# A pipelined transformer loop on one core: the same parts of a step in another order on every engine

## The diff under test

The same parts are run, each once per unit. Their order in a step differs on TensorE, VectorE, ScalarE and GpSimd, and some run one step later for their unit (the first number after the name): the first score tile, the transpose of k1, the second output projection by its place, and the first and third feed-forward products with their GELUs and gates. The bank lists follow the new order. `hidden` waits for the new W1 at its product 1, which is now the first of a unit, and SyncE reloads W1 one step later.

```diff
 PJ = [("sin_k1", 1), ("vev0", 1), ("vev1", 1), ("sin_q0", 0), ("sin_q1", 0), ("sin_k0", 0)]
-TB = [("evP0", 2), ("evP1", 2), ("ev_q0", 1), ("ev_q1", 1), ("ev_k0", 1), ("ev_k1", 1)]
-SB = [("msk1", 2), ("evO0", 2), ("evO1", 2), ("msk0", 1)]
-F6 = [("add2", 4), ("gat1", 3), ("res", 2)]
-F7 = [("cen", 3), ("fsd", 3), ("norm", 3), ("gat0", 3), ("gat2", 3)]
+TB = [("ev_k1", 2), ("evP0", 2), ("evP1", 2), ("ev_q0", 1), ("ev_q1", 1), ("ev_k0", 1)]
+SB = [("msk0", 2), ("msk1", 2), ("evO0", 2), ("evO1", 2)]
+F6 = [("res", 3), ("add2", 4), ("gat1", 3)]
+F7 = [("gat0", 4), ("gat2", 4), ("cen", 3), ("fsd", 3), ("norm", 3)]
 def vacated(pe, u, banks, own):
...
         reload(st, 0, next_part, "q")
         reload(st, 0, next_part, "k")
+        reload(st, 3, next_w1)
         reload(st, 2, next_wo)
         reload(st, 3, next_w2)
         reload(st, 0, next_part, "v")
         run(values, 1)
-        reload(st, 2, next_w1)
         ahead(st, 3, next_fv)
         ahead(st, 3, next_tab)
...
     def hidden(u, j):
         pe.wait_ge(S["aff"], u.n + 1)
-        if j == 0 and u.b == 0:
+        if j == 1 and u.b == 0:
             pe.wait_ge(S["w1_in"], 16 * u.layer + 16)
         vacated(pe, u, (F7, F6, F7)[j], f"gat{j}")
         m = FFP[j]
...
             if u is not None:
                 part(u, *args)
+        run(scores, 2, 0)
+        run(hidden, 4, 0)
+        run(turn, 2, "k1")
+        run(project, 1, "k1")
+        run(hidden, 4, 2)
         run(scores, 2, 1)
-        run(project, 1, "k1")
-        run(out_proj, 3, 0, False)
+        run(out_proj, 3, 0, True)
+        run(out_proj, 3, 1, False)
+        run(project, 1, "v0")
         run(down, 4)
+        run(project, 1, "v1")
         run(mean, 3)
-        run(project, 1, "v0")
         run(turn_p, 2, 0)
+        run(project, 0, "q0")
+        run(turn_p, 2, 1)
+        run(attend, 2, 0)
+        run(turn, 1, "q0")
         run(variance, 3)
-        run(project, 1, "v1")
+        run(project, 0, "q1")
         run(spread, 3)
-        run(turn_p, 2, 1)
-        run(project, 0, "q0")
-        run(turn, 1, "q0")
-        run(hidden, 3, 0)
-        run(attend, 2, 0)
         run(turn, 1, "q1")
-        run(project, 0, "q1")
         run(attend, 2, 1)
         run(turn, 1, "k0")
-        run(hidden, 3, 2)
+        run(project, 0, "k0")
         run(hidden, 3, 1)
-        run(scores, 1, 0)
-        run(project, 0, "k0")
-        run(turn, 1, "k1")
-        run(out_proj, 2, 1, True)
     pe.wait_ge(S["pads"], 68)
     for l in range(LAYERS):
...
             if u is not None:
                 part(u, *args)
+        run(cosine, 1, "k0")
         run(sine, 1, "k0")
+        run(mask_add, 2, 0)
+        run(gate, 4, 0)
+        run(row_max, 2, 0)
+        run(gate, 4, 1)
+        run(cosine, 1, "k1")
         run(mask_add, 2, 1)
+        run(sine, 1, "k1")
         run(row_max, 2, 1)
+        run(gate, 4, 2)
+        run(residual, 3)
         run(row_sum, 2, 0)
-        run(residual, 3)
-        run(cosine, 1, "k1")
         run(row_inv, 2, 0)
-        run(sine, 1, "k1")
-        run(norm_max, 1, "q")
+        run(add_down, 4)
+        run(row_sum, 2, 1)
+        run(row_inv, 2, 1)
         run(centre, 3)
-        run(row_sum, 2, 1)
-        run(add_down, 4)
-        run(row_inv, 2, 1)
         run(norm_inv, 1, "q")
-        run(rstd, 3)
         run(norm2, 1, "k0")
-        run(normal, 3)
         run(norm2, 1, "k1")
         run(norm_max, 1, "k")
         run(cosine, 0, "q0")
         run(sine, 0, "q0")
         run(norm_inv, 1, "k")
         run(norm2, 0, "q0")
-        run(gate, 3, 0)
+        run(rstd, 3)
+        run(normal, 3)
         run(cosine, 0, "q1")
         run(sine, 0, "q1")
         run(norm2, 0, "q1")
-        run(gate, 3, 1)
-        run(mask_add, 1, 0)
-        run(gate, 3, 2)
-        run(row_max, 1, 0)
-        run(cosine, 0, "k0")
+        run(norm_max, 0, "q")
     dve.wait_ge(S["pads"], 68)
     for l in range(LAYERS):
...
         act.wait_ge(S["cen"], u.n + 1)
         if u.earlier(1):
-            act.wait_ge(S["hid1"], u.n)
+            act.wait_ge(S["hid2"], u.n)
         nc.scalar.activation(fq, fc, ACT.Square).then_inc(S["fsq"], 1)
     def f_sqrt(u):
...
         run(x_shift, 0)
         reload(st, 0, "q")
+        run(gelu, 4, 1)
+        run(gelu, 4, 0)
+        run(turned, 2, "k1")
+        run(square, 1, "k1")
         run(x_high, 0)
+        run(gelu, 4, 2)
+        run(norm_sqrt, 1, "q")
         run(exps, 2, 0)
-        run(square, 1, "k1")
-        run(f_shift, 3)
-        run(exps, 2, 1)
-        run(norm_sqrt, 1, "q")
-        run(f_square, 3)
         reload(st, 0, "k")
         run(v_out, 1, 0)
+        run(exps, 2, 1)
+        run(f_shift, 3)
+        run(v_out, 1, 1)
+        run(f_square, 3)
+        run(p_out, 2, 0)
+        run(square, 0, "q0")
+        run(p_out, 2, 1)
+        reload(st, 0, "v")
+        run(norm_sqrt, 1, "k")
+        run(o_out, 2, 0)
+        run(turned, 1, "q0")
         run(f_sqrt, 3)
-        run(p_out, 2, 0)
-        run(v_out, 1, 1)
-        run(p_out, 2, 1)
+        run(square, 0, "q1")
+        run(turned, 1, "q1")
         run(affine, 3)
-        run(square, 0, "q0")
-        run(turned, 1, "q0")
-        run(norm_sqrt, 1, "k")
-        run(gelu, 3, 0)
-        run(o_out, 2, 0)
-        reload(st, 0, "v")
-        run(turned, 1, "q1")
-        run(square, 0, "q1")
         run(o_out, 2, 1)
         run(turned, 1, "k0")
-        run(gelu, 3, 2)
-        run(gelu, 3, 1)
         run(square, 0, "k0")
-        run(turned, 1, "k1")
     for l in range(LAYERS):
         for b in range(BATCH):
...
         reload(st, 0, split_part, "q", w_next)
         run(add, 1, "k0")
+        run(less_max, 2, 0)
+        run(x_low, 0)
         run(less_max, 2, 1)
+        reload(st, 0, split_part, "k", w_next)
         run(p_norm, 2, 0)
-        run(x_low, 0)
         run(p_norm, 2, 1)
-        reload(st, 0, split_part, "k", w_next)
         run(scale, 1, "q0")
         run(scale, 1, "q1")
         run(add, 1, "k1")
+        reload(st, 0, split_part, "v", w_next)
         run(scale, 1, "k0")
-        reload(st, 0, split_part, "v", w_next)
+        run(add, 0, "q0")
         run(scale, 1, "k1")
-        run(add, 0, "q0")
         run(add, 0, "q1")
-        run(less_max, 1, 0)
     for l in range(LAYERS):
         for b in range(BATCH):
```

## What the kernel has to compute

```python
def attn_layer(x, Wqkv, qs, ksc, Wo):          # 16 heads of 64, windows of 32 tokens
    q, k, v = split_heads(x @ Wqkv)
    q = l2norm(q) * qs;  k = l2norm(k) * ksc
    q = q * cos * scale + rotate_half(q) * sin * scale
    k = k * cos / scale + rotate_half(k) * sin / scale
    sim = where(mask, -max, q @ look_back(k).T * 8)   # each window sees itself and the one before
    return merge_heads(softmax(sim) @ look_back(v)) @ Wo

def ffn_layer(x, g, bln, W1, b1, W2, b2):      # inner width 341
    xn = (x - mean) / sqrt(var + 1e-5) * g + bln
    a, gate = split(xn @ W1 + b1, 2)
    return a * gelu(gate) @ W2 + b2

for i in range(6):
    x = attn_layer(shift_tokens(x), ...) + x
    x = ffn_layer(shift_tokens(x), ...) + x
```

## Where the time went without the edit

| | before |
|---|---|
| time, median of 3 runs | 2155.09 us (2152.03 to 2160.3) |
| the profiled execution: time, span | 2161.41 us, 2159.3 us |
| granted TensorE clock, mean | 0.961 |
| TensorE matmuls, busy | 1911.7 us (89%) |
| VectorE busy | 1516.5 us (70%) |
| ScalarE busy | 1485.2 us (69%) |
| GpSimd busy | 1274.9 us (59%) |
| chain that ended last: TensorE / VectorE / issue | 64% / 15% / 12% |

### Its profile

How to read it: one execution, slowest core, us unless ns; L and a number is a source line. 1 busy time by engine, 2 the same in 40 slices (tenths; PEclk the granted TensorE clock), 3 DMA queues, 4 the chain that set the end, 5 groups by cost and what they waited for, 6 DMA issues and landing times.

```text
span 2159.3 us, 78174 instructions
## 1 busy us (share of the span) xinstructions
PE 1911.7 (89%) x33500; PEld 1545.6 (72%) x33500; DVE 1516.5 (70%) x2525; ACT 1485.2 (69%) x2288; POOL 1274.9 (59%) x681
## 2 busy tenths in 40 slices
PE   6899998658988988998999998998898898999996
PEld 6455555537877877877877877787787787787775
DVE  2878776357867776777877776786677777677762
ACT  2488878536766776777776776776677677777763
POOL 1000000057777876878777786777777687767661
PEclk7999999879999999999999999999999999999996
DMA  4000000012232322223232332223232223323130
GB/s 138 9 1 1 0 1 0 6 37 68 52 76 58 85 71 69 66 68 85 60 80 51 78 77 69 68 55 83 61 92 56 67 68 76 76 58 76 39 81 16
DMA packets 69502, 123.05 MB, mean 57 GB/s; under 512 B 15088, under 2 KB 17008, under 8 KB 68656
## 3 DMA queue, kind: packets, MB, share of 16 engines
q1 hardware_dynamic: 69168, 118.19, 22.8%
HBM read 21.15 MB, written 2.62 MB: 11 GB/s over the span
## 4 chain that ended last, share of the span: by engine, by line
PE 64%; DVE 15%; issue 12%; ACT 5%; POOL 4%; DMA 1%; DVEq 0%; SPq 0%; POOLq 0%; ACTq 0%
PE ps L682 9%; PE ps L642 9%; PE ps L656 6%; PE ps L732 6%; PE ps L630 5%; PE ps L695 4%; PE ps L634 4%; PE ps L631 4%; PE ps L666 3%; DVE arena L1031 3%; PE ps L510 3%; DVE arena L1018 2%; DVE arena L986 2%; POOL arena L1486 2%; PE ps L532 1%
## 5 line engine op out<-in xcount | busy, mean ns | idle before, releaser
L1467 POOL TENSOR_TENSOR arena<-arena 128x1024 f32<-128x1024 f32 x192 | 453.4, 2370 | 52.0 <-DVE arena L986 52.0
L974 DVE TENSOR_TENSOR arena<-ps,tab 128x1024 f32<-128x1024 f32 x192 | 234.2, 1220 | 224.5 <-ACT arena L1279 212.2
L1474 POOL TENSOR_TENSOR arena<-arena 128x1024 f32<-128x1024 f32 x192 | 361.8, 1904 | 30.3 <-DVE arena L1011 30.3
L1279 ACT ACTIVATE arena<-ps 128x1024 f32<-128x1024 f32 x192 | 196.1, 1021 | 231.8 <-PE ps L634 231.7
L1480 POOL TENSOR_TENSOR arena<-arena 128x1024 f32<-128x1024 f32 x96 | 184.4, 1921 | 238.2 <-DVE arena L1025 238.2
L630 PE MATMUL ps<-w_hi,x_hi 128*128 128x512 f32 x576 | 261.2, 453 | 52.1 <-DVE arena L986 34.2
L1486 POOL TENSOR_TENSOR arena<-arena 128x1024 f32<-128x1024 f32 x96 | 182.8, 1904 | 113.6 <-DVE arena L1039 113.6
L682 PEld LDWEIGHTS ps<-arena 64*64 64x64 f32 x12288 | 196.1, 137 | 63.2 <-issue 63.2
L631 PE MATMUL ps<-w_lo,x_hi 128*128 128x512 f32 x576 | 232.8, 404 | 6.5 <-issue 6.5
L682 PE MATMUL ps<-arena 64*64 64x32 f32 x12288 | 210.1, 222 | 29.4 <-issue 28.0
L986 DVE TENSOR_TENSOR arena<-ps,tab 128x1024 f32<-128x1024 f32 x192 | 230.6, 1201 | 0.0
(11 more groups left out here) (130 smaller groups left out, 3845.2 us busy)
## 6 DMA issues: line engine op xcount, KB each, us to landing
arena<-arena SPq DMA_DIRECT2D x672, 128.0 KB
arena<-arena SPq DMA_DIRECT2D x96, 64.0 KB
arena<-w_qk SPq DMA_DIRECT2D x10, 512.0 KB, 4.0
arena<-w_att SPq DMA_DIRECT2D x6, 512.0 KB, 4.2
wo<-w_att SPq DMA_DIRECT2D x24, 128.0 KB, 3.0
w<-w_ffn SPq DMA_DIRECT2D x6, 341.0 KB, 3.4
tables<-arena SPq DMA_DIRECT2D x1, 1536.0 KB, 5.1
tab<-tables SPq DMA_DIRECT2D x6, 256.0 KB, 3.2
```

The costliest lines, as they stand in the source:

```text
L974: nc.vector.tensor_tensor(rotated[f].rearrange("p (h d) -> p h d", d=DH), p_ps.rearrange("p (h d) -> p h d", d=DH), rep(tab[u.layer % 2][: ...
L1467: nc.gpsimd.tensor_tensor(rotated[f], rotated[f], sines[int(f[1])], ALU.add).then_inc(S["add_" + f], 1)
L1474: nc.gpsimd.tensor_tensor(r, r, rep(ninv[f], 2, DH), ALU.mult).then_inc(S["scl_" + f], 1)
```

## A guess before measuring

TensorE was taken to set the pace in the layers, with only its waits to be won: 2155 us less 55 us of waits plus 10 us of new costs gave 2110 us, range 2080 to 2148.

## Measured

Change in run time: +4.4%.

The changed kernel takes 2248.38 us (median of 4 runs, 2238.35 to 2261.17) against 2156.94 us for the kernel before on the same chip: a ratio of 1.044 (95% interval 1.0383 to 1.0497). It is 91 us slower, where 2110 us was forecast.

The account below looks back on a forecast made before the run.

Parts of the forecast that it names:

- the price of the new waits: Expected cost against the gain: 10 us for VectorE's dense step beginning and ScalarE's extra table change together.
- VectorE's dense first 12 us of a step: Eight large operations of about 1.2 us and three gates, almost without slack; shares the 10 us cost with the table change.
- one more table change on ScalarE: ScalarE goes back from GELU to square root, exponential, square root each step; shares the 10 us cost with dense VectorE.
- the 30.5 us wait for the second rotation product: TensorE idle ahead of projections until that product frees their bank; part of the 75.3 us of winnable waits.
- the waits of which three quarters would go: TensorE's waits for residual, second rotation product and copy of V, 75.3 us in all; some 55 us expected to go.
- Its strongest way to the other side: VectorE slips in the dense stretch, TensorE waits about 1.2 us more in 48 steps: about 2195 us; slower given 0.13.
- down's wait for the residual: TensorE idle 36.9 us ahead of the down product for VectorE's residual addition; the first V projection was to cover it.
- The wait for the copy of V: TensorE idle 7.9 us over the layers for V's copy; the down product was to cover it.
- The waits without a releaser: TensorE idle 67.4 us ahead of score and attention matmuls, with no releaser in the profile ("issue"); expected to stay.

## Afterwards

### Why the prediction was wrong

The forecast was 2110 us, a gain of 45 us; the changed kernel took 2248 us, 1.044 times the kernel before (1.0383 to 1.0497).

**The main cause.** The new order moves TensorE's transpose of the rotated q0 tile behind the first attention product, close ahead of the q1 projection. The first rotation product of the next unit's q0, on VectorE, overwrites the buffer that this transpose reads and waits for it; the second product follows; and the q1 projection needs the PSUM bank that both read. Transpose, two products of 1.2 us each and the projection so became a chain of engines in series, with 0.5 us of other TensorE work beside it. TensorE stood idle about 2.2 us in most steps: its wait ahead of projections rose from 30.5 to 115.5 us. Around this idle time its granted clock was down from 2.4 to 1.2 GHz for 3 to 10 us in most steps, and its mean fell from 0.961 to 0.917. With a second buffer for rotated q0, and the new order left as it was, the kernel took 2108.5 us. So this one dependency cost about 140 us. With matmuls of constants put into the wait the kernel took 2194.6 us at a clock of 0.968, which makes about 54 us of it the clock's and 86 us the wait's; by TensorE's busy time in the profiled executions (1978.7 us, 1903.2 us with the second buffer) the clock's part is up to 75 us.

**The clock.** The forecast had no term for it. In one step the trace shows full speed up to the wait, 0.58 in the 3 us with TensorE busy 0.35 us, 0.50 in the next 3 us, and full speed again after about 5 us. In 11 steps the clock had fallen already ahead of this wait, behind a shorter one of 1.2 to 1.7 us in the attention product, and was low for 10.2 us in ten of them. The Trainium skill, "TensorE: Matmul & The Clock Gate", Part 1, "What's actually happening", says that a hardware monitor sets the array's clock by how busy the array has lately been, to half or to full rate. The traces agree in this: the clock fell at idle times of TensorE, and its mean came back to 0.968 where matmuls filled the regular one.

**The step that failed** is the price of the new waits. The forecast put them at 10 us, with VectorE's dense first 12 us of a step and one more table change on ScalarE as their only places, and it counted the 30.5 us wait for the second rotation product among the waits of which three quarters would go. That wait rose by 85.0 us instead, and the lower clock, for which there was no term, came on top. The forecast asked which part empties a PSUM bank for the next; it didn't ask what a later transpose releases, the buffer `rotated["q0"]`. Its strongest way to the other side was VectorE slipping in the dense stretch, with 2195 us; the loss came from elsewhere and was larger. (That figure doesn't follow from its own terms either: 1.2 us in each of 48 steps on 2155 us, with the gain lost, is about 2213 us.)

**The gain.** That down's wait for the residual goes, covered by the V projection, was right: 36.9 us became 1.4 us. The wait for the copy of V went from 7.9 to 5.0 us. The waits without a releaser, expected to stay, went from 67.4 to 62.9 us. With the second buffer, so without the overwriting, the new order was 40 us faster than the kernel before (ratio 0.9804, 0.9749 to 0.9859), against the 45 us that were forecast. The terms were met less well than their sum: 50.2 of the 75.3 us of waits went there, two thirds instead of three quarters, and the waits without a releaser rose by 10.7 us, to 78.1 us. The forecast had 10 us in that direction, but for VectorE and the table change, and no run shows that these two cost anything; that the sums agree so closely is in part luck.

**Putting the transpose back is not enough.** With the transpose of q0 ahead of the attention product again, the kernel took 2156.9 us, 1.0053 times the kernel before. The wait for the rotation fell to 19.4 us, but the transpose then directly followed that of P in the same PSUM bank and waited 1.2 us for ScalarE's copy in 47 steps, 56.9 us in all. The kernel before has the q0 projection between the two. From the other side, the kernel before with its transpose of q0 made late took 2242.8 us, so the late transpose alone is as costly in the old order. There the wait shows under another name, 58.0 us between the transposes of q0 and q1 for their bank, but in 39 of the 47 steps the q1 projection behind them still waited for the rotation products, begun after the transpose of q0. So the chain through the buffer set the time there too. Its clock stayed at 0.961.

**Open.** Why the clock was low behind 44 of the 53 waits and not behind the other 9, when most of both are 1.8 to 2.3 us long, wasn't settled, nor why it fell behind waits of only 1.2 to 1.7 us ahead of 11 of them. The 28 us of busy time more in the kernel before with the late transpose, at an unchanged clock, are open too.

### What to carry to other kernels

When a part is moved in a software pipeline, ask of it two things: what it needs, and what it releases. A reader that comes later holds back the next writer of its single buffer, and here that writer stood ahead of the engine that sets the pace. On the engine that sets the pace, one idle stretch of 2 us in each step cost 1.6 times its own length or more once the clock fell around it (140 us against 86 us). A wait can also hide under another: ask which release came last ahead of the part that stands still. So look at the granted clock beside each regular wait, and give a tile that is rewritten each step a second buffer ahead of moving its reader.

### What was unexpected of the hardware

The granted clock fell to half at idle times of about 2 us, and at some of 1.2 to 1.7 us, in a kernel whose TensorE is busy for 88% of the time; yet regular waits of 1.2 us, one in nearly every step, left its mean at 0.960 and 0.961 in the two kernels that had them. Added matmuls made the kernel faster: 105.0 us of matmuls of constants, of no use to the result, took 54 us off the time.
